# Attention scores of the first head pairs issued among the rope steps of the second batch, with one program in place of two

## The diff under test

The two blocks become one. The rope steps go by batch, then by half of the heads, so the pairs of the first batch's first heads are whole after four steps, and the first batch after eight. From step 7 on, PE and DVE take chunks of scores between the projections and products of the rope steps, and from step 11 items of pair 0 and 1. One PSUM pair serves the rope from step 10 and one serves the items. Stacks 1 and 2 and the probabilities lie over memory of the first batch's steps, stack 3 over memory of all steps; engines wait for the stores before they write there. POOL now sums in place. The 64-row weights of the q steps are padded with zeros to 128 rows, and `w_q` is held twice so that `qcT` has 128 rows. ROWS_STEP names the steps in which ACT issues the maxima rows of pair 0 and 1.

```diff
+ROPE = [(q, half, 2 * b + t2) for b in range(B) for half in (0, 1) for q in (0, 1) for t2 in range(2)]
+CONT = [(q, 2 * b + t2) for b in range(B) for q in (1, 0) for t2 in range(2)]
+AHEAD = len(ROPE) // B
+V0 = 2
+LOAD0_AT = 4
+SET_AT = 6
+ONE_PAIR_FROM = 10
...
+def rope_banks(i):
+    return ((2, 3), (4, 5))[i % 2 if i < ONE_PAIR_FROM else 1]
...
+CHUNKS_AT = [0] * 7 + [8, 8, 8, 6, 6, 6, 6, 6, 4]
+CHUNKS_UPTO = [sum(CHUNKS_AT[:i]) for i in range(len(ROPE) + 1)]
+ITEMS_AT = [0] * 11 + [4, 4, 4, 0, 4]
+TURNED_ITEMS = [range(sum(ITEMS_AT[:i]), sum(ITEMS_AT[:i + 1])) for i in range(len(ROPE))]
+ROWS_STEP = (11, 15)
+M1 = sum(ITEMS_AT)
...
+def chunks_by(n):
+    n1, c1 = M1 - LEAD - 1, CHUNKS_UPTO[-1]
+    if n < n1 + 5:
+        return min(3 * NC, c1 + 4 * (n - n1))
+    return min(2 * NC + 2 + 2 * n, 3 * NC + 3 * (n - n1 - 4), NG * NC + TURN_POS + 1)
...
-        with ExitStack() as ph1:
+        with ExitStack() as low:
...
-            w_krp, w_qrp = sb1("w_krp", [P, 2, 2, P]), sb1("w_qrp", [QR, 2, 2, P])
+            w_krp, w_qrp = sb1("w_krp", [P, 2, 2, P]), sb1("w_qrp", [P, 2, 2, P])
...
-            block = ph1.enter_context(nc.Block())
...
+        def early_over(eng):
+            for slot in range(2, SLOTS):
+                eng.wait_ge(s_rst[slot], 64 * (AHEAD // SLOTS))
+            for c in range(CSLOTS):
+                eng.wait_ge(s_cst[c], 32 * len(range(c, len(CONT), CSLOTS)))
+            eng.wait_ge(s_pr, AHEAD)
+            eng.wait_ge(s_vs, NB)
+        def low_over(eng):
+            for slot in range(2):
+                eng.wait_ge(s_rst[slot], 64 * stores_before(len(ROPE) + slot))
...
+            # sync, in rope step i
+                if i == LOAD0_AT:
...
+                    load(sp, 0)
...
+                if i == AHEAD:
+                    early_over(sp)
+                    load(sp, 1)
+                if i == AHEAD + 2:
+                    load(sp, 2)
+            low_over(sp)
+            load(sp, 3)
+            sp.dma_start(spread_sb[:, :, :], a["spread"]).then_inc(s_sp, 16)
...
+            # scalar
+            for i in range(len(ROPE)):
+                if i in ROWS_STEP:
+                    act.wait_ge(s_nl, ROWS_STEP.index(i) + 1)
+                    rows(act, ROWS_STEP.index(i))
+                for m in TURNED_ITEMS[i]:
+                    item(m)
+                act.wait_ge(s_rot, 2 * i + 2)
...
+            # vector
+            for i in range(len(ROPE)):
+                rope_products(i)
+                if i >= 1:
+                    rope_low(i - 1)
+                if 1 <= i <= len(CONT):
+                    content_low(i - 1)
...
+                for x in range(CHUNKS_UPTO[i], CHUNKS_UPTO[i + 1]):
+                    chunk(x)
...
+            # tensor
+            project_rope(0)
+            for i in range(len(ROPE)):
+                chunks = list(range(CHUNKS_UPTO[i], CHUNKS_UPTO[i + 1]))
+                items = TURNED_ITEMS[i]
+                for x in chunks[:SRING]:
+                    chunk(x)
+                for m in items[:2]:
+                    item(m)
+                    item_sums(m)
+                if i + 1 < len(ROPE):
+                    project_rope(i + 1)
+                if i < len(CONT):
+                    between(i)
+                rest = chunks[SRING:]
+                for n, m in enumerate(items[2:]):
+                    for x in rest[n * 2:n * 2 + 2]:
+                        chunk(x)
+                    item(m)
+                    item_sums(m)
+                for x in rest[2 * len(items[2:]):]:
+                    chunk(x)
+            pe.wait_ge(s_w, 16 * NW)
+            for m in range(M1, NG * NI + LEAD):
+                n = m - LEAD
+                lo, hi = chunks_by(n - 1), chunks_by(n)
...
```

More of the change, by code:

```diff
@@ L37 @@
 NPT = 6
-SPREAD_AT, PROJECT_AT, STD_AT, TURN_AT, TURNED_AT = (2, 5), (2, 10), (3, 4), (3, 7), (3, 9)
+SPREAD_AT, PROJECT_AT, STD_AT, TURN_AT, TURNED_AT = (14, 5), (14, 10), (15, 4), (15, 7), (15, 9)
 LEAD = 4
@@ L42 @@
 SLOTS = 4
-SUM_AT = (1, 3)
+SUM_AT = (13, 3)
+STAGE_AT = 6
+CSLOTS = 3
+NW = 6 + 2 * E + 4
 EXP_LN = "natural_log_exp_and_others"
@@ L132, in build @@
         dcount, pcount = [0], [0]
[L135 removed]
+        av = sb("av", [P, 2, TB])
+        with ExitStack() as low:
             def sb1(name, shape, dt=F32):
[L137 removed]
+                return low.enter_context(nc.sbuf_tensor(name, shape, dt))
             cos, sin = sb1("cos_sb", [P, T]), sb1("sin_sb", [P, T])
[L140 to L431 removed]
@@ new lines, in early_over, with load @@
+        def early_over(eng):
[8 more added lines that the diff above has]
+                eng.wait_ge(s_rst[slot], 64 * stores_before(len(ROPE) + slot))
+        def load(sp, g):
+            r = g % RING
+            for dst, src, cut in ((q_st[r], qs, 2 * QK), (k_st[r], ks, QK)):
+                heads = src[2 * g:2 * g + 2, :, :].rearrange("h r t -> r h t")
+                for first, many, row in ((0, 80, 0), (80, 32, 0), (112, 8, 32)) if cut == 2 * QK else (
+                        (0, 32, 0), (32, 8, 32), (40, 80, 0)):
+                    sp.dma_start(dst[first:first + many, :, :].bitcast(F32),
+                                 heads[row:row + many, :, :]).then_inc(s_ld[r], 16)
@@ new lines, in rows, with ones_rows @@
+        def rows(eng, g):
+            for part in range(2):
+                eng.dma_start(q_st[g % RING][SR + part:SR + part + 1, :, :].bitcast(F32).rearrange(
+                    "p h (t q) -> p (h t) q", q=P), nmax[:, g % 2, part, :].bitcast(F32)).then_inc(s_row[g % 2], 16)
+        def ones_rows(eng, r):
+            for part in range(2):
+                eng.dma_start(k_st[r][SR + part:SR + part + 1, :, :].bitcast(F32).rearrange("p h (t q) -> p (h t) q", q=P),
+                              ones[:, :].bitcast(F32)).then_inc(s_onek[r], 16)
@@ new lines, in _, with stage, clear_later @@
+        @block.gpsimd
+        def _(pool):
+            pool.memset(w_qrp[QR:P, :, :, :].rearrange("c h x q -> c (h x q)"), 0.0).then_inc(s_wp, 1)
+            pool.memset(w_qd[QR:P, :], 0.0).then_inc(s_wp, 1)
+            pool.wait_ge(s_wp, 2)
+            pool.wait_ge(s_wa, 16 * 5)
+            pool.wait_ge(s_wb, 16 * 8)
+            for half in range(2):
+                for x in range(2):
+                    for dst, src in ((w_krp, w_kr), (w_qrp, w_qr)):
+                        v = src[:, :].rearrange("c (h x r) -> c x r h", x=2, r=RH)[:, x, :, 8 * half:8 * half + 8]
+                        pool.tensor_copy(dst[0:src.shape[0], half, x, :].rearrange("c (r h) -> c r h", r=RH),
+                                         v).then_inc(s_wp, 1)
+            def stage(g):
+                pool.tensor_copy(v_st[:, g % RING, :, :, 0:HD],
+                                 values[:, g // RING, :, (g % RING) * VW:(g % RING + 1) * VW].rearrange(
+                                     "p t (h d) -> p t h d", d=HD)).then_inc(s_vst, 1)
+            def clear_later(m):
+                g, j = divmod(m, NI)
+                qb, kb, q0 = ITEMS[j]
+                if kb < 4 * qb:
+                    return
+                v = P + kb * P - q0
+                tri = probs[:, m % NPT, :, 0:v]
+                pool.wait_ge(s_ex, m + 1)
+                pool.affine_select(out=tri, in_=tri, pattern=[[0, 2], [1, v]], compare_op=ALU.is_ge, fill=0.0,
+                                   base=P - v, channel_multiplier=-1).then_inc(s_cz, 1)
+            for i in range(len(ROPE)):
+                pool.wait_ge(s_pr, i + 1)
+                for x, op in enumerate((ALU.subtract, ALU.add)):
+                    pool.tensor_tensor(prod[:, i % 2, 0, x, :], prod[:, i % 2, 0, x, :], prod[:, i % 2, 1, x, :],
+                                       op).then_inc(s_rot, 1)
+                if i == AHEAD - 1:
+                    pool.wait_ge(s_set, 1)
+                    pool.wait_ge(s_vs, NB)
+                    for g in range(RING):
+                        stage(g)
+                for m in TURNED_ITEMS[i]:
+                    clear_later(m)
+            pool.wait_ge(s_w, 16 * NW)
+            for n, (dst, src) in enumerate(((w_gr, w_g), (w_ur, w_u))):
+                pool.tensor_copy(dst[:, 0, :, :], src[:, :, :]).then_inc(s_wr, 1)
+                pool.wait_ge(s_wr, 2 * n + 1)
+                pool.tensor_tensor(dst[:, 1, :, :], src[:, :, :], dst[:, 0, :, :].bitcast(F32), ALU.subtract).then_inc(s_wr, 1)
+            for m in range(M1, NG * NI):
+                clear_later(m)
+                g, j = divmod(m, NI)
+                if (g, j) == SUM_AT:
+                    sum_numerators(pool, 0)
+                if j == STAGE_AT and RING <= g + RING - 1 < NG:
+                    pool.wait_ge(s_pv, g * NI + NPT)
+                    stage(g + RING - 1)
@@ new lines, in _, with exps, evacuate, item @@
+        @block.scalar
+        def _(act):
+            for dst, src in ((ident[:, :], a["ident"]), (w_q[:, 0, :], a["W_q"]), (w_q[:, 1, :], a["W_q"]),
```

(247 more changed lines are left out.)

740 lines of the change are left out of this document (269 added, 471 removed).

## What the kernel has to compute

```python
# x: [B=2, T=1024, D=128], H=16 heads, HEAD_DIM=8, ROPE_DIM=32; float32
xn = layernorm(x)
kv_c = rmsnorm(xn @ W_kv) * g_kv               # [.., 32]
q_c = xn @ W_q                                 # [.., 64]
k = concat(heads(kv_c @ W_kdec), rope(heads(xn @ W_krope)))    # 8 + 32 rows a head
q = concat(heads(q_c @ W_qdec), rope(heads(q_c @ W_qrope)))
v = heads(kv_c @ W_vdec)
attn = softmax(causal(q @ k.T / sqrt(40)))
x = x + (attn @ v) @ W_o + layernorm(xn) * ln_g + ln_b   # the expert-choice branch comes to this
# then linear attention and a mixture of 8 experts on layernorm(x)
```

## Where the time went without the edit

| | before |
|---|---|
| time, median of 3 (lowest to highest) | 490.02 us (489.71 to 490.51) |
| profiled execution: time, span | 491.0 us, 489.3 us |
| PE busy | 429.0 us (88%) |
| DVE busy | 366.1 us (75%) |
| ACT busy | 236.8 us (48%) |
| POOL busy | 144.0 us (29%) |
| mean granted TensorE clock | 0.883 of full |

### One profiled run, no edit

One profiled execution on the slowest core, in us unless ns is written; L12 is line 12 of the kernel. 1 busy time (PEld: TensorE's weight loads), 2 busy tenths in 40 slices (PEclk: granted clock), 3 DMA queues, 4 the chain that ended last, 5 costly groups with the idle time before them and its releaser, 6 DMA issues.

```text
span 489.3 us, 6977 instructions
## 1 busy us (share of the span) xinstructions
PE 429.0 (88%) x2248; PEld 248.6 (51%) x2248; DVE 366.1 (75%) x1071; ACT 236.8 (48%) x339; POOL 144.0 (29%) x209
## 2 busy tenths in 40 slices
PE   1978799900898999999999999999999987979997
PEld 0532224400554545545555555555554555858986
DVE  5689998531794888888888878888797977767353
ACT  1423323211004677676776666766677654363321
POOL 0247777634001212121222212122231411160052
PEclk9989855555555999999999999999999998997999
DMA  8618999768992556975578665786611013700531
GB/s 220 162 48 261 310 329 321 250 199 193 229 181 50 120 150 144 204 150 156 146 170 203 135 161 142 184 199 135 199 44 46 23 43 100 173 1 0 126 92 44
DMA packets 39556, 73.94 MB, mean 151 GB/s; under 512 B 7952, under 2 KB 14864, under 8 KB 39520
## 3 DMA queue, kind: packets, MB, share of 16 engines
q1 hardware_dynamic: 37664, 72.79, 57.3%
q10 hardware_dynamic: 1856, 0.71, 0.6%
HBM read 42.67 MB, written 30.47 MB: 150 GB/s over the span
## 4 chain that ended last, share of the span: by engine, by line
PE 56%; DVE 11%; DMA 6%; issue 1%; ACT 1%; SPq 1%; ACTq 0%; DVEq 0%
PE bank L822 16%; PE bank L862 14%; PE st_ps L841 13%; DMA q_st<-nmax 2%; DMA attended<-av 2%; DMA k_st<-k_parts 2%; DVE masked_sb L733 2%; PE bank L1239 2%; PE st_ps L1249 2%; PE st_ps L1215 1%; PE st_ps L1213 1%; DVE mx_part L737 1%; PE bank L1195 1%; SPq L579 1%; DVE xn L787 1%
## 5 line engine op out<-in xcount | busy, mean ns | idle before, releaser
L671 ACT ACTIVATE probs<-st_ps 128x1024 f32<-128x1024 f32 x192 | 152.1, 828 | 102.5 <-PE st_ps L841 99.2
L822 PE MATMUL bank<-k_st,q_st 120*128 120x512 f32 (+3 forms) x384 | 137.8, 413 | 26.5 <-DMA k_st<-k_parts 25.3
L733 DVE CUSTOM_DVE_ANT_0 masked_sb<-bank,causal_sb 128x256 f32<-128x256 f32 (+3 forms) x256 | 118.0, 485 | 37.8 <-PE bank L822 37.3
L822 PEld LDWEIGHTS bank<-k_st,q_st 120*128 120x128 f32 x384 | 74.1, 202 | 109.0 <-DVE mx_part L733 46.3
L841 PE MATMUL st_ps<-q_st,k_st 122*128 122x512 f32 (+3 forms) x384 | 108.5, 367 | 3.6 <-ACT probs L671 2.4
L641 POOL TENSOR_SCALAR_AFFINE_SELECT probs<-probs 128x256 f32<-128x256 f32 (+1 forms) x128 | 54.9, 449 | 154.2 <-ACT probs L671 154.1
L737 DVE TENSOR_REDUCE mx_part<-bank 128x1 f32<-128x512 f32 x128 | 87.5, 684 | 11.7 <-PE bank L822 11.6
L862 PE MATMUL bank<-probs,v_st 128*16 128x512 f32 (+3 forms) x768 | 86.6, 500 | 0.5 <-ACT av L677 0.5
L841 PEld LDWEIGHTS st_ps<-q_st,k_st 122*128 122x128 f32 x384 | 63.5, 194 | 16.5 <-ACT probs L671 9.8
L275 ACT ACTIVATE rhi<-rot 128x1024 fp32r<-128x1024 f32 x16 | 16.9, 1057 | 53.2 <-POOL rot L246 53.2
L244 POOL TENSOR_TENSOR rot<-prod 128x512 f32<-128x512 f32 x16 | 28.5, 1779 | 32.7 <-DVE prod L350 32.6
(11 more groups left out here) (166 smaller groups left out, 428.7 us busy)
## 6 DMA issues: line engine op xcount, KB each, us to landing
q_st<-q_parts SPq DMA_DIRECT2D x16, 640.0 KB
k_st<-k_parts SPq DMA_DIRECT2D x16, 640.0 KB
attended<-av SPq DMA_DIRECT2D x32, 256.0 KB, 5.9
k_parts<-rhi SPq DMA_DIRECT2D x16, 256.0 KB, 3.3
k_parts<-rlo SPq DMA_DIRECT2D x16, 256.0 KB, 3.3
q_parts<-rhi SPq DMA_DIRECT2D x16, 256.0 KB, 3.2
q_parts<-rlo SPq DMA_DIRECT2D x16, 256.0 KB, 3.2
q_st<-q_parts SPq DMA_DIRECT2D x16, 256.0 KB
```

The lines of the kernel that those rows point to most:

```text
L671: nc.scalar.activation(probs[:, m % NPT, :, 0:w], st_ps[m % 2][:, :, 0:w], ACT.Exp, scale=SCALE).then_inc(s_ex, 1)
L733: nc.vector.tensor_tensor_reduce(out=masked[:, m % SRING, 0:n], in0=ps[:, 0:n], in1=causal_sb[:, TB - n:TB], scale=1.0, scalar=NEG, op0=AL ...
L822: nc.tensor.matmul(s_ps[e % SRING][:, 0:n], q_st[0:SR, k % RING, h, t * P:(t + 1) * P], k_st[0:SR, k % RING, h, c * TB:c * TB + n], start= ...
```

## On the chip

Slower: a run takes 1.2% more time than it did.

The changed kernel took 497.09 us (median of 4, 495.41 to 497.67) against 490.26 us before: a ratio of 1.0124, 95% interval 1.0076 to 1.0172. It is slower by 1.2%, where 474 us was forecast.

What follows compares the result with a forecast made beforehand. The prediction took DVE to bound the rope and PE the sums, with PE out of work between. From 490 us it took 8 (earlier rope end) and 15 (12 items), added 4 (chunks) and 3 (stack 3): 474 us, range 463 to 485.

Steps and rivals of the forecast that it cites:

- the premise: Kernel before: DVE bounds the rope, PE has no work from about 98 to 123 us, then sums take 1.27 us an item.
- The first chunks were put at 64 us: Rope, step 7: chunks of scores start at 64 us, when the first stack has landed behind a DMA share of 0.98.
- The rope was to end at 148 us: End of the rope steps: at 148 us, 8 us ahead of the first sums of the kernel before.
- the waits in the steps: Last nine rope steps: waits for stack 1, two sets of maxima rows and PE, estimated at 16 us.
- 12 items would be summed: By the rope's end: 12 items already summed, worth 15 us at 1.27 us each.
- 3 us were put for waiting for stack 3: Behind the rope: waiting for stack 3 to land costs 3 us.
- 4 us for chunks still to be caught up: Behind the rope: the lead in chunks is 17 short of before, which costs 4 us.
- The way to the other side that was named: Mixed steps: clock stays at 0.50, steps last 12 us, rope ends at 172 us, kernel 492 us; slower given 0.07.
- the clock rose once items joined: Rope steps with items: the clock, at 0.50 through dense single-pass chunks before, was expected to rise; no size given.
- 0.90 for faster: Whole kernel: chance of 0.90 that the change makes it faster by over 0.2%.

## Review

### Why the prediction was wrong

**The main cause.** The kernel came out at 497.1 us and not at 474 us because the lead that PE gained during the rope was given back behind it. Stack 3 lies over memory of all rope steps, so its load starts only when the rope has ended (160.8 us), and because items of pair 0 are done early, the load of stack 4 follows at once: 3.9 MB in stacks, with 0.5 MB of spread matrix between, at a DMA share of 1.04. By 167.4 us PE had made all 72 chunks of pairs 0 to 2, and in its order a chunk of pair 3 came next, which needs stack 3, although 8 items of pair 1 had no sums yet. It stood idle for 6.8 us, ran at a mean clock of 0.53 from 174 to 190 us, and made 12 items between 167 and 200 us where the kernel before made 25. With the chunks of pair 3 freed from stack 3 the wait moved to the store of the sums (494.4 us); with the stores moved ahead of the loads as well it moved to the maxima rows (492.4 us); with stack 4's load cut to 48 KB on top it went (482.1 us). That is 8 to 10 us for one load of 1.97 MB, and 15 us in all from the changed kernel to this last one, of which 11 to 12 us at the least are behind the rope. Moving the stores ahead alone, with nothing freed, also gave 492.4 us.

**Point by point.**

- The kernel before is bound by DVE in the rope, idle for 25 us behind it, and by PE from the first sums on, at 1.27 us an item. This was the premise, and it held: from 200 to 380 us PE is busy for 179.7 of 180 us in the changed kernel.
- The first chunks were put at 64 us. They started at 67.9 us, with PE waiting 1.9 us for stack 0. Some 2 us of this are of the profiled execution alone: its first low part was made at 35.0 us, and at 32.8 us in the run with only the stores moved ahead, whose code up to there is the same.
- The rope was to end at 148 us. Its last low part ended at about 157 us, 9 us late: 4 us by the start, and 5 us by the waits in the steps, put at 16 us and about 21 us in fact. Stack 1 kept PE waiting for 9.1 us, and the steps with items went at about 10 us each, where 6.5 us were measured with chunks alone. One PSUM pair for the items makes PE wait for each exponential.
- By then 12 items would be summed. They were: 48 matmuls, or 12 items, at 155 us.
- After the rope, 3 us were put for waiting for stack 3, and 4 us for chunks still to be caught up. **The 3 us are the step that failed.** Set 12 items at 157.3 us and 1.27 us each from there on, with 4 us for chunks to catch up and 3 us of waiting: 40 items would be summed at 200 us. There were 28, so the term was short by 12 items, about 15 us, where the wait for stack 3 itself took 6.8 us. The load of stack 3 alone was priced; left out were the load of stack 4, the store and the rows that share the DMA engines with it, and the slow clock behind PE's idle time. From the changed kernel to the one without stack 4's bytes, the stores' delay and the wait for stack 3, the time fell by 15.0 us, to 482.1 us. Of this some 3 to 4 us can lie ahead of the rope's end, as the last low part started at 155.2 us in the trace of the changed kernel and at 151.4 us in that of the last one, with the same rope; the rest is behind it. The 482.1 us are about the 474 us forecast and the 5 to 9 us by which the rope was late.
- The sum with the measured terms: 474, and 9 us for the rope, and 15 us behind it, less 3 us by which the part after the attention was shorter (86.5 us from the last sum's start to the end, before 89.7 us), is 495 us. The kernel took 497.1 us, so 2 us are left unexplained.
- The way to the other side that was named, mixed steps at clock 0.50 that end the rope at 172 us, did not happen: the clock rose once items joined, as was expected: 0.65 from 100 to 120 us, 0.91 and 0.87 in the two stretches of 20 us behind, and the rope ended at 157 us. The kernel was slower for another reason, and 0.90 for faster was far too sure.

**What paid and what did not.** With the chunks in the rope steps and no items there, the kernel took 483.6 us, 1.5% less than before (interval 0.8 to 2.2%; its four runs lie between 480.3 and 487.3 us). The rope took about 12 us less, PE had 12 more items to do while stack 3 landed, and the loads of stacks 3 and 4 were 14.9 us apart instead of 3.5. The items added to the rope steps took back most of what they brought (12 us for 15.2 us of work), and they used up what would have hidden the loads.

The Trainium skill, "DMA: Bandwidth & Descriptors", section "Issuing engines are not separate DMA queues", says that transfers started by different engines run on the same 16 DMA engines and interleave. The traces agree: the maxima rows on ACT's queue took 9.2 us to land while SP's queue loaded two stacks at a DMA share of 1.04, and 2.4 us in the run with 48 KB for stack 4, where the share over those 2.4 us was 0.35.

What stays open is how the 15 us divide between idle time and slow clock, as no run held the clock and kept the waits. An estimate: PE made 52 matmuls in 14.45 us of busy time between 174 and 190 us; at the 0.159 us each of 200 to 380 us (1130 in 179.69 us) they would take 8.3 us. So about 6 us are the clock, 6.8 us the idle time before it, and the rest shorter waits. The mix of matmuls is not quite the same in the two stretches.

### What to carry to other kernels

When work is moved ahead of a point at which memory becomes free, count what the engine has left to do, in the order of its program, from that point until the first transfer into that memory has landed: a lead that is not covered by input is only a longer wait. Price the whole queue at such a point (all loads that become due there, and the small stores and rows that share the engines), not the one load that is waited for. And where a removed wait comes back under another name, as here with 6.8, 7.3 and 5.5 us, look at the bytes under way and not at the next wait.

### What the runs showed of the hardware

- The granted clock was down at 0.50 by 57 to 59 us in both kernels. In the kernel before it fell while PE had no wait of over 1.3 us, with projections of 64 rows and products of 32 rows. In the changed kernel it fell around an idle time of 3.9 us. So this says nothing for or against the zeros that pad the q weights to 128 rows, and no run leaves them out. Windows, first before:

```profile
55.00:57.00 2.00, 1.28 (x3) 0.67 (x4) 2.00 (x4) 0.37 (x1) 1.25 (x1) 1.00 0.97 307
57.00:59.00 2.00, 2.00 (x4) 0.50 (x2) 2.00 (x4) 0.00 (x0) 2.00 (x2) 0.66 0.96 321
59.00:61.00 2.00, 1.86 (x3) 0.64 (x3) 1.52 (x3) 1.54 (x2) 1.28 (x2) 0.50 1.02 346
```

and after, with the line of the timeline (start us, us, what, idle time before it) that shows the wait:

```profile
55.00:57.00 2.00, 0.77 (x1) 0.50 (x2) 2.00 (x4) 0.27 (x1) 1.70 (x1) 0.72 0.99 333
57.00:59.00 2.00, 2.00 (x5) 0.77 (x4) 2.00 (x4) 1.39 (x2) 0.35 (x1) 0.50 0.60 133
```

```profile
56.23 2.08 PE L860 MATMUL bank<-qcT_b,w_qd 128*128 128x512 f32 x2 [3.90 <-DVE clo L724]
```

- An idle PE costs twice. After the 6.8 us from 167.4 us the clock was 0.60 between 170 and 180 us and 0.55 between 180 and 190 us, though PE was busy for 9.5 of the 10 us from 180 us on. The Trainium skill, "TensorE: Matmul & The Clock Gate", section "What's actually happening", has the clock halved when the array is idle and released by activity. The fall agrees; the release is less simple here, as in the kernel before the clock stayed at 0.50 through chunks that kept PE busy for 5.00 of 5 us (130 to 135 us).
- A transfer's time to land depends on what is under way with it: the 256 KB store of pair 0's sums took 12.7 us behind a stack load and the spread matrix, and 4.8 us ahead of them; 8 KB of maxima rows took 9.2 us beside the stack loads, and 2.4 us without that of stack 4.
